# One value product in place of two, mask products in 32x32 tiles, and a new stage order

### What does this kernel compute?

```python
# attention 0 (x, x, mask0) and attention 1 (x, ctx, mask1)
scores = jnp.einsum('bhqd,bhkd->bhqk', q, k) / jnp.sqrt(dk)
scores = jnp.where(mask, scores, -1e9)
out = jnp.einsum('bhqk,bhkd->bhqd', softmax(scores), v)
x = x + out @ Wo + bo            # after both: x = x + relu(x @ W1 + b1) @ W2 + b2
# attention 2: keys and values from ctx
scores = jnp.where(allow, q k / sqrt(dk), NEG)           # allow: key <= query
s = softmax(scores) * allow
dist = sqrt(clip((sum(s) - cumsum(s)) * |i - j|, 0))
scores = scores * clip(exp(dist * gamma), 1e-5, 1e5)
out = softmax(where(allow, scores, NEG)) v
x = layer_norm(x + out @ Wo.T + bo); x = layer_norm(x + relu(x @ W1.T + b1) @ W2.T + b2)
```

### What does the change do?

The stage VL is gone from TensorE's work; its eviction now reads the low 32 rows of the two halves of the full value product of attention 2 (V.2), and frees that bank in place of the eviction of V.2. The mask products of attention 0 and 1 write 32 query rows each (one half of one sequence) with start set, in place of two accumulating products of 64 rows; the score products over them stay 32x64. The stage lists and ages are new throughout. The lists are cut here to the steady one; fill, drain and ages change in the same manner.

```diff
 STEADY = (
-    "T.2.1 S.1.0 D2.2.0 V.1 MAX.1.0 K.0 get.Q.0 V.0 T.2.3 SUB.1.0 D2.2.1 N.2.1 N.2.2 S.1.1 PX.2.1 MAX.1.1 get.V.1 "
-    "N.2.3 PV.2.1 E1.2.1 PM.2.0 PV.2.2 PM.2.1 T.1.0 PV.2.3 get.K.0 V.2 SUB.1.1 PV.1.0 get.V.0 PX.2.3 S.1.2 N.1.0 "
-    "LG.2.0 D3.2.0 PX.1.0 get.V.2 MAX.1.2 LG.2.1 OT.2 T.1.1 SUB2.2.0 K.1 SUB.1.2 S.2.2 get.OT.2 OP.2 VL MAX2.2.0 "
-    "LOADX get.K.1 PX.1.1 D3.2.1 COPY.2.2 get.VL OUT X1 T.2.0 get.OP.2 S.2.3 PX.2.0 LN.0.1 COPY.2.3 LN.0.0 T.1.2 "
-    "PV.2.0 S.1.3 get.X2T get.K.2 X2T K.2 MAX.2.2 NX.0 E1.2.2 H.1.0 get.H.1.0 PX.1.2 PV.1.1 get.H.1.1 N.2.0 LOADM.0 "
-    "PX.1.3 S.0.0 H.1.1 T.1.3 E1.2.3 MASK.1 MAX.1.3 SUB.1.3 PV.1.2 MAX.2.3 get.H.1.2 PV.1.3 STORE get.OT.1 LOADC "
-    "get.H.1.3 KM.2 PX.0.0 N.1.1 MAX.0.0 get.H.0.0 S.0.1 SUB.0.0 PX.0.1 N.1.2 LG.2.2 H.1.2 T.0.0 OT.1 get.H.0.1 "
-    "get.H.0.2 N.1.3 D2.2.2 MAX.0.1 SUB.2.2 SUB.0.1 H.1.3 get.H.0.3 get.OP.1 MAX.0.2 N.0.0 SUB.0.2 MASK.0 SUB.2.3 "
-    "PX.0.2 D2.2.3 OP.1 S.0.2 PM.2.2 LN.1.1 PV.0.0 H.0.0 LG.2.3 D3.2.2 PX.0.3 T.0.1 MAX.0.3 H.0.1 S.0.3 get.Y.1 Y.1 "
-    "MAX2.2.1 SUB.0.3 LN.1.0 MAX2.2.2 H.0.2 H.0.3 X3 KM.1 T.0.2 PM.2.3 get.Q.2 NX.1 COPY.2.0 SUB2.2.1 get.Y.0 Y.0 "
-    "T.0.3 KM.0 PV.0.1 PV.0.2 LOADM.1 Q.2 PV.0.3 N.0.1 S.2.0 N.0.2 OT.0 S.2.1 SUB2.2.2 D3.2.3 N.0.3 MAX.2.0 MAX2.2.3 "
-    "SUB.2.0 OP.0 get.OT.0 COPY.2.1 T.2.2 Q.0 SUB2.2.3 E1.2.0 get.OP.0 MAX.2.1 Q.1 SUB.2.1 PX.2.2 get.Q.1")
+    "get.Q.1 PM.2.0 get.V.1 PM.2.1 V.1 S.1.0 E1.2.1 PV.2.1 PX.2.3 D2.2.0 T.2.3 get.V.0 PV.2.2 V.0 MAX.1.0 N.2.1 "
+    "SUB.1.0 get.K.0 N.2.2 LOADM.0 K.0 LG.2.0 D2.2.1 S.1.1 PV.2.3 MAX.1.1 get.V.2 V.2 SUB.1.1 T.1.0 N.2.3 S.1.2 "
+    "MAX.1.2 D3.2.0 PX.1.0 OT.2 get.VL T.1.1 SUB.1.2 get.OT.2 OP.2 PV.1.0 LG.2.1 COPY.2.2 PX.1.1 get.OP.2 MAX2.2.0 "
+    "S.2.2 X1 S.2.3 N.1.0 LN.0.1 COPY.2.3 T.2.0 LN.0.0 D3.2.1 SUB2.2.0 K.1 S.1.3 X2T PX.2.0 T.1.2 NX.0 get.K.1 "
+    "MAX.2.2 K.2 LOADM.1 MAX.1.3 KM.2 OUT SUB.1.3 H.1.0 S.0.0 MAX.2.3 PV.1.1 get.X2T MAX.0.0 N.1.1 SUB.0.0 H.1.1 "
+    "T.1.3 N.2.0 LOADC N.1.2 SUB.2.2 D2.2.2 get.K.2 N.1.3 get.H.1.0 PX.1.2 MAX.0.1 PV.2.0 E1.2.2 PV.1.2 get.H.1.1 "
+    "T.0.0 D2.2.3 PX.1.3 get.OP.1 E1.2.3 SUB.0.1 get.Y.1 MASK.1 PV.1.3 get.H.1.2 SUB.2.3 N.0.0 get.OT.1 H.1.2 "
+    "MAX.0.2 get.H.1.3 SUB.0.2 S.0.1 PM.2.2 MAX2.2.1 PM.2.3 OT.1 PX.0.0 H.1.3 OP.1 D3.2.2 MAX.0.3 LN.1.0 LG.2.2 Y.1 "
+    "get.H.0.0 PV.0.0 S.0.2 SUB.0.3 H.0.0 get.H.0.1 NX.1 SUB2.2.1 KM.1 H.0.1 T.0.1 get.Y.0 STORE N.0.1 KM.0 D3.2.3 "
+    "PX.0.1 H.0.2 S.0.3 H.0.3 SUB2.2.2 get.H.0.2 get.H.0.3 X3 PX.0.2 N.0.2 LN.1.1 LG.2.3 PX.0.3 T.0.2 get.Q.2 MASK.0 "
+    "COPY.2.0 MAX2.2.2 Y.0 T.0.3 PV.0.1 Q.2 PV.0.2 N.0.3 PX.2.1 get.OT.0 COPY.2.1 PV.0.3 SUB.2.0 S.2.0 MAX.2.0 T.2.1 "
+    "E1.2.0 OT.0 S.2.1 T.2.2 MAX2.2.3 get.OP.0 OP.0 MAX.2.1 Q.0 PX.2.2 SUB2.2.3 Q.1 get.Q.0 SUB.2.1 LOADX")
...
@@ -209,7 +211,7 @@
         return self.number[stage, g]
 
 
-MISC = Turns({"Q", "K", "V", "OT", "OP", "H", "Y", "X1", "X2T", "X3", "PV", "VL"})
+MISC = Turns({"Q", "K", "V", "OT", "OP", "H", "Y", "X1", "X2T", "X3", "PV"})
 SCORES = Turns({"S"})
 TAILS = Turns({"T"})
 
@@ -364,7 +366,6 @@
                         for f in (1, 2):
                             sp.wait_ge(*written(g - CS, "K", f))
                             sp.wait_ge(*written(g - CS, "V", f))
-                        sp.wait_ge(*written(g - CS, "VL"))
                         sp.nop(nofuse=True)
                     sp.dma_start(cT[g % CS][:, :], ctx_in[:, g * TOK:(g + 1) * TOK]).then_inc(c_loaded[g % CS], 16)
                 elif kind == "LOADM":
@@ -401,7 +402,7 @@
 
             for stage, g in PROGRAM:
                 kind = stage[0]
-                if not rest and (kind in ("OT", "H", "Y", "X2T") or kind == "VL" or kind in ("Q", "K", "V") and stage[1] > 0):
+                if not rest and (kind in ("OT", "H", "Y", "X2T") or kind in ("Q", "K", "V") and stage[1] > 0):
                     rest = True
                     pe.wait_ge(rest_loaded, 16)
                 if kind in ("Q", "K"):
@@ -439,20 +440,6 @@
                                       src[:, n * SEQ:(n + 1) * SEQ], wv[:, 64 * e:64 * e + 64],
                                       start=True, stop=True)
                     last.then_inc(ready, 1)
-                elif kind == "VL":
-                    bank, ready = take(g, stage)
-                    pe.wait_ge(c_loaded[g % CS], 16 * (g // CS + 1))
-                    pe.nop(nofuse=True)
-                    wv = w("v2").rearrange("p (e m a d) -> p e m a d", e=2, a=2, d=DK)
-                    for n in range(2 * PAIRS):
-                        for a in range(2):
-                            for e in range(2):
-                                h = 2 * a + e
-                                last = mm(bank[32 * h:32 * h + 32, n * 32:(n + 1) * 32]
-                                          .rearrange("p (m d) -> p m d", d=DK),
-                                          cT[g % CS][:, n * SEQ:n * SEQ + LOW], wv[:, e, :, a, :],
-                                          start=True, stop=True)
-                    last.then_inc(ready, 1)
                 elif kind == "S":
                     _, f, p = stage
                     n = SCORES(g, *stage)
@@ -467,14 +454,15 @@
                     pe.nop(nofuse=True)
                     k, quad = p % 2, p // 2
                     if f < 2:
-                        for h in range(2):
-                            for r in range(ROWS):
-                                row = slice(32 * r, 32 * r + 32)
-                                for s in range(2):
-                                    mm(s_ps[64 * s:64 * s + 64, r, 0:QH * SEQ]
-                                       .rearrange("p (j k) -> p j k", k=SEQ), spread[row, h, :],
+                        for r in range(ROWS):
+                            row = slice(32 * r, 32 * r + 32)
+                            for s in range(2):
+                                for h in range(2):
+                                    at = 64 * s + LOW * h
+                                    mm(s_ps[at:at + LOW, r, 0:QH * SEQ]
+                                       .rearrange("p (j k) -> p j k", k=SEQ), spread[row, 0, 0:LOW],
                                        bias[f][row, h, 2 * p + s, None, :].broadcast_to([32, QH, SEQ]),
-                                       start=h == 0, stop=False)
+                                       start=True, stop=False)
                     else:
                         for r in range(ROWS):
                             row = slice(32 * r, 32 * r + 32)
@@ -522,8 +510,6 @@
                     bank, ready = take(g, stage)
                     if p == 0:
                         pe.wait_ge(*left(g, "V", f))
-                        if f == 2:
-                            pe.wait_ge(*left(g, "VL"))
                     short = f == 2 and p % 2 == 0
                     for q in range(1 if short else 2):
                         pe.wait_ge(probs_ready, 2 * t + (2 if short else 1 + q))
@@ -641,17 +627,19 @@
                     for e in range(2):
                         last = A(vb[f][64 * e:64 * e + 64, :, :, 9 * e:9 * e + DK],
                                  bank[64 * e:64 * e + 64, :].rearrange("p (n m d) -> p n m d", m=HP, d=DK), ACT.Copy)
-                    last.then_inc(free, 1)
+                    if f < 2:
+                        last.then_inc(free, 1)
                 elif got and kind == "VL":
                     if g:
                         act.wait_ge(*written(g - 1, "PV", 2, PAIRS - 2))
                     else:
                         act.wait_ge(setup_pool, 14)
-                    bank, free = source(g, stage)
+                    bank, free = source(g, ("V", 2))
                     for h in range(4):
+                        a, e = h // 2, h % 2
                         last = A(vl[32 * h:32 * h + 32, :, :, 9 * h:9 * h + DK],
-                                 bank[32 * h:32 * h + 32, 0:256].rearrange("p (n m d) -> p n m d", m=4, d=DK),
-                                 ACT.Copy)
+                                 bank[64 * e:64 * e + LOW, :]
+                                 .rearrange("p (n m a d) -> p n m a d", m=4, a=2, d=DK)[:, :, :, a, :], ACT.Copy)
                     last.then_inc(free, 1)
                 elif got and kind == "OT":
                     f = stage[1]
```

More of the change, by code:

```diff
@@ L34 @@
 STEADY = (
[12 rows of a table removed]
-FILL = (
[58 rows of a table removed]
-DRAIN = (
[58 rows of a table removed]
-AGE_WORDS = (
[15 rows of a table removed]
-    "OUT",
-    "STORE",
[12 rows of a table added]
+FILL = (
[43 rows of a table added]
+DRAIN = (
[75 rows of a table added]
+AGE_WORDS = (
+    "LOADX",
[15 rows of a table added]
+    "OUT STORE",
 )
```

### What did one profiled run look like?

How to read it: one execution, slowest core, us unless ns; L and a number is a source line. 1 busy time by engine, 2 the same in 40 slices (tenths; PEclk the granted TensorE clock), 3 DMA queues, 4 the chain that set the end, 5 groups by cost and what they waited for, 6 DMA issues and landing times. The chain is left out here.

```text
span 1165.8 us, 53555 instructions
## 1 busy us (share of the span) xinstructions
PE 997.0 (86%) x23584; PEld 609.0 (52%) x23584; DVE 841.5 (72%) x1436; ACT 767.7 (66%) x1219; POOL 600.7 (52%) x504
## 2 busy tenths in 40 slices
PE   5797888989898899999898999989898898978564
PEld 2554454645555556565655565565555555553431
DVE  2557777767786868788787878688786778776552
ACT  3447575766866668686868677586867677575551
POOL 3234544655554565555554665555655464455660
PEclk8998999999998999999999999899999999999677
DMA  5000000000000000010100000000100000000000
GB/s 174 16 17 16 3 24 23 13 17 20 22 2 26 17 25 17 2 40 3 40 3 26 17 26 17 24 18 3 47 4 3 26 3 13 2 4 10 11 1 19
DMA packets 18899, 23.15 MB, mean 20 GB/s; under 512 B 1648, under 2 KB 14320, under 8 KB 18544
## 3 DMA queue, kind: packets, MB, share of 16 engines
q1 hardware_dynamic: 18672, 19.74, 5.4%
HBM read 15.54 MB, written 4.19 MB: 17 GB/s over the span
## 5 line engine op out<-in xcount | busy, mean ns | idle before, releaser
L710 ACT ACTIVATE pt<-t_ps 128x512 f32<-128x512 f32 x352 | 191.7, 594 | 43.2 <-PE t_ps L517 42.2
L912 POOL TENSOR_TENSOR ex<-ex,distg 128x512 f32<-128x512 f32 x64 | 113.0, 1766 | 205.8 <-DVE rtot L788 205.8
L517 PE MATMUL t_ps<-const,ss 128*128 128x128 f32 x1408 | 196.0, 282 | 16.5 <-ACT pt L710 5.7
L517 PEld LDWEIGHTS t_ps<-const,ss 128*128 128x128 f32 x1408 | 165.6, 145 | 81.0 <-issue 79.2
L753 DVE TENSOR_REDUCE mx<-s_ps 128x16 f32<-128x1024 f32 x128 | 155.8, 1217 | 56.8 <-PE s_ps L494 54.2
L896 POOL TENSOR_TENSOR ex<-sm,mxa 128x512 f32<-128x512 f32 x64 | 106.9, 1671 | 142.5 <-DVE mxa L778 142.4
L672 ACT ACTIVATE hT<-m_ps,V 128x512 f32<-128x512 f32 x128 | 87.8, 686 | 137.7 <-PE m_ps L587 137.2
L933 POOL TENSOR_SCALAR km<-kx,const 128x512 f32<-128x512 f32 x192 | 130.1, 700 | 70.4 <-PE s_ps L494 49.7
L922 POOL TENSOR_TENSOR ss<-te,mxb 128x512 f32<-128x512 f32 x64 | 104.8, 1639 | 111.6 <-DVE mxb L799 90.7
L761 DVE TENSOR_TENSOR ss<-s_ps,mx 128x1024 f32<-128x1024 f32 x128 | 156.1, 1220 | 8.3
L540 PEld LDWEIGHTS m_ps<-vb,pt 128*32 128x32 f32 x10240 | 108.3, 111 | 75.4 <-issue 73.0
(11 more groups left out here) (86 smaller groups left out, 1625.8 us busy)
## 6 DMA issues: line engine op xcount, KB each, us to landing
xA<-x SPq DMA_DIRECT2D x16, 256.0 KB, 2.6
cT<-ctx_in SPq DMA_DIRECT2D x16, 256.0 KB, 2.7
mask_in<-mask SPq DMA_DIRECT2D x32, 128.0 KB, 2.5
out<-yo SPq DMA_DIRECT2D x16, 256.0 KB, 2.9
W<-weights SPq DMA_DIRECT2D x1, 1536.0 KB, 8.5
const<-consts SPq DMA_DIRECT2D x1, 832.0 KB, 9.7
W<-weights SPq DMA_DIRECT2D x1, 192.0 KB, 2.4
const<-consts SPq DMA_DIRECT2D x1, 178.0 KB, 3.1
```

Source lines behind the costliest of these rows:

```text
L517: last = tr(t_ps[:, q, j * P:(j + 1) * P], ss[t % SS][:, c:c + P], ident)
L710: A(pt[t % PT][:, 4 * q:4 * q + 4, :], t_ps[:, q, :].rearrange("p (m t) -> p m t", m=4), ACT.Exp).then_inc(probs_ready, 2 if short else 1)
L912: g_.tensor_tensor(e, e, distg[k][:, :, :], ALU.mult).then_inc(dist_done, 1)
```

### How long did it take before?

| what | us |
|---|---|
| median of 3 runs | 1160.86 (1159.75 to 1163.66) |
| the profiled execution's own time | 1167.58 |
| its span | 1165.8 |
| TensorE busy (weight loads apart) | 997.0 (86%) |
| VectorE busy | 841.5 (72%) |
| ScalarE busy | 767.7 (66%) |
| GpSimd busy | 600.7 (52%) |

### What was predicted before the run?

TensorE was taken to bound the kernel; 14.7 us (value product) plus 11 us (mask products) gave about 26 us, kept as 24 for waits on VectorE and ScalarE: 1137 us, range 1120 to 1155.

### What happened to the run time?

The kernel needs nearly the same time, 0.5% more.

The changed kernel took 1166.65 us (median of 20 runs, 1162.06 to 1178.12), the kernel before 1161.37 us (20 runs, 1154.66 to 1175.62). The ratio is 1.005, 95% interval 1.0028 to 1.0071: slower by half a per cent, where 24 us less had been forecast. Some executions of any kernel here are over 1.5% above its fastest; the ratios leave these out and so are not quotients of the medians.

What follows compares the result with a forecast made beforehand.

Steps and rivals of the forecast that it cites:

- The step that sized the mask products at 11 us less: Mask products of attention 0 and 1: at most 0.12 us saved per block over 128 blocks, 8 to 15.4 us, taken as 11.
- The step that took group busy time per block as a lower bound for the saving, 8 us: Mask products: busy time per block, 56.3 us over 128 against 12.0 over 32 causal, gives at least 8 us saved.
- The step that took the removed value product off the path one for one, 14.7 us: Separate low-half value product on TensorE: 12.7 us busy plus 2.0 us idle before it, all leaving the span.
- the case that the prediction named as the strongest way to the other side: TensorE waits for the late low-half eviction or score bank: 2 us in each of 16 groups, 32 us, about 1168 us.
- The new order can give or take some microseconds: New stage order everywhere, fill and drain included, where TensorE is partly idle: some microseconds either way.
- TensorE's time in the score stages is on the path: TensorE, busiest in the middle: work taken from it shortens the span nearly one for one, unless new waits open.

### Why was the prediction wrong?

**The main cause.** The mask products in 32x32 tiles under score products of 32x64 made each of the 128 score stages 90 ns longer. Put alone into the kernel before, they made it 1.09% slower (0.7 to 1.5%); taken out of the changed kernel, they brought it from 1.005 to 0.995 of the time before. 128 times 90 ns is 11.5 us, 1% of the time. The 90 ns are a difference: the shorter mask pass saves 109 ns a stage, and the change of shape behind it costs 200. The second cause is that the removed value product, forecast at 14.7 us, gave nothing, as told below.

**The step that sized the mask products at 11 us less failed, in sign, and is the main one.** It took the interval from the first mask product to the first score product of the causal stage, 0.12 us, as the bound for the new stage. But in the causal stage both kinds of product are 32x32. In the changed kernel the interval was 258 ns, against 242 before. The first score product started 208 ns after the last mask product, 70 ns before that one's recorded end; before, 86 ns after it, 182 ns before that end. (The profile models the ends of products.) The score weights too were loaded only then, where before they were loaded under the mask products. The first and second halves of the score products lay 267 ns apart in place of 216, and the last eight of them were issued over 47 ns in place of 24. So 16 + 51 + 23 = 90 ns came on top.

That it is the change of shape, and no other property of the new mask products, is shown from two sides. With the score products in 32x32 tiles too, the same mask products were followed by score products after 120 ns. With one 32x64 mask product in place of each pair of 32x32 (the mask of the upper 32 query rows left out) the pass had the same 256 columns, the score products followed after 133 ns, the stage took 677 ns, and the kernel took 0.984 of the time before. Neither shows what inside TensorE takes the time of the second half of the score products; that stays open.

The Trainium skill, in TensorEngine Tiling (Array Packing), section Key Properties, says that "Changing tiling mode (not just tile) drains the TensorE". The traces agree as to the delay: the first product of a new shape started 208 ns after the last of the old, and 86 ns after it without the change of shape. The page gives no length for it.

**The step that took group busy time per block as a lower bound for the saving, 8 us, failed too.** The busy time of the masks' group did fall by 12.3 us and that of the score products rose by 7.0. In sum that is less, while the stage grew from 786 to 876 ns. Before, mask and score products overlapped by some 180 ns in each stage, and this time stood in both groups; after, they overlap by 70.

**The step that took the removed value product off the path one for one, 14.7 us, failed.** Alone in the kernel before, the single product changed nothing (ratio 1.0014, 0.998 to 1.005). Two things took its gain. In the order of the kernel before, the product stood between OP.2, the output product of attention 2, and X1, the transposes that need VectorE's result of OP.2. From the start of OP.2 to that of X1 it was 2.03 to 2.06 us in eight of the nine steady turns with the product and 1.99 to 2.02 without: TensorE waited 0.24 us before X1 with it and 0.89 us without. It filled a wait and was not on the path. In the order of the changed kernel other products stand there and X1 does not wait in the steady turns, but there the second thing comes in, the low-half copies.

The copies now read the bank of the full product, so they stand where TensorE and ScalarE need that bank and that time. In the changed kernel ScalarE works without a gap there. One turn, TensorE and ScalarE:

```profile
570.18 0.66 PE L540 MATMUL m_ps<-const,on 128*128 128x128 f32 x4
570.67 1.04 PE L505 MATMUL t_ps<-const,ss 128*128 128x128 f32 x8
573.16 1.10 PE L546 MATMUL m_ps<-oT,W 128*128 128x512 f32 x2 [1.45 <-ACT oT L649]
569.74 1.08 ACT L698 ACTIVATE pt<-t_ps 128x512 f32<-128x512 f32 x2
570.71 1.60 ACT L640 ACTIVATE vl<-m_ps 32x256 f32<-32x256 f32 x4
572.33 0.69 ACT L649 ACTIVATE oT<-m_ps,V 128x512 f32<-128x512 f32 x1
```

The transposes of OT.2 had ended at 570.84, but their eviction began at 572.33, 0.02 us after the end of the four low-half copies. TensorE's next stage, OP.2, waited 1.36 us for it in each steady turn (mean of six turns), more than the 0.76 us of the removed product. In the kernel before, the same copies ran outside this chain, behind the eviction of `oT`, after 1.03 us in which ScalarE was idle:

```profile
575.58 0.69 ACT L661 ACTIVATE oT<-m_ps,V 128x512 f32<-128x512 f32 x1
...
577.70 0.62 ACT L684 ACTIVATE sm<-s_ps 128x512 f32<-128x512 f32 x1
579.34 1.62 ACT L652 ACTIVATE vl<-m_ps 32x256 f32<-32x256 f32 x4 [1.03 <-PE m_ps L451]
```

This was the case that the prediction named as the strongest way to the other side, with 2 us a group and a chance of 0.08; it came with 1.4, and it ate the gain of the value product alone. It isn't the bank alone. With the copies taken from SBUF, the bank free early, and the copies right behind OT.2's eviction, the wait moved to the score stages of attention 2 and the kernel was no faster (1.0095; its granted clock was lower too, 0.94 against 0.96, and no run tells the two apart). With them later, where ScalarE has idle time, it took 0.995 of the time before, 1% less than the changed kernel; with the copies of all groups but the first left out it took 0.996, no less. If this and the 1% of the old mask products add up, the change with both put right would be at about 0.985; that is an estimate from the two ratios, and no run had both.

**"The new order can give or take some microseconds" held.** The changed kernel with the old mask products was at 0.9947, the single product alone at 1.0014. Their quotient, 0.993, is what the order gave, about 8 us, if the parts add up; no run had the new order alone, and the 8 us are net of the copies' wait, which stood in the changed kernel with the old mask products too (1.4 us a turn). Beside the mask loss of 12 us and next to nothing from the single product, that makes the 5 us that were measured. The timeline shows where the order helps. OP.2 of the fifth and of the eleventh group, first in the kernel before and then in the changed one:

```profile
448.51 1.13 PE L560 MATMUL m_ps<-oT,W 128*128 128x512 f32 x2
838.11 1.13 PE L560 MATMUL m_ps<-oT,W 128*128 128x512 f32 x2
```

```profile
440.45 1.10 PE L546 MATMUL m_ps<-oT,W 128*128 128x512 f32 x2 [1.29 <-ACT oT L649]
840.17 1.10 PE L546 MATMUL m_ps<-oT,W 128*128 128x512 f32 x2 [0.82 <-ACT oT L649]
```

The changed kernel reaches the first point 8.1 us earlier and needs 6.4 us less from the second to the end (321.3 in place of 327.7). Between them a turn takes 66.6 us in place of 64.9: the gain of the order lies in the fill and the drain, and the steady turns lose.

**What held**, beside this, is that TensorE's time in the score stages is on the path: 90 ns more and 200 ns less a stage both came out in the total.

### What carries over to other kernels?

Read the cost of a tile shape from a place where the neighbours have the shapes that they will have; a product in a smaller tile pays where what follows it has the same tile, and a pair of shapes in one small stage can cost more than half a pass saves. Take stage times from start to start in the timeline, not from the busy time of groups, when products overlap. Before a removed product is counted as a gain, look at what the next stage on its engine waits for: if another engine's result comes no earlier, the product only filled a wait. When a product is removed by reading another's bank twice, look at what the second reading delays on the evicting engine and how long it keeps the bank; a copy that had a slot in idle time can lose it.

### What did the runs show of the hardware?

- A change of tile shape on TensorE, from 32x32 to 32x64 between two passes of 256 columns, cost 200 ns a stage. Only 125 of them lie ahead of the first product of the new shape (258 ns from the start of the old ones in place of 133). The weights of the new shape were not loaded ahead, and the first pass of eight 32x64 products in f32 took 267 ns to the next pass in place of 216.
- Sixteen 32x32 mask products of 256 columns in bf16, each with its own moving operand, were issued within 50 ns, and score products of the same shape followed after 120 ns.
- Four copies of 32x256 f32 on ScalarE took 1.60 us from PSUM and 1.76 us from SBUF.
